# First group of a selective-scan stage: projections in four PSUM banks, weight scaling and statistics under the stage before, a later second half of dt

## What was changed

In the attention's last unit DVE now does the statistics of the first 14 row tiles, and POOL their powers, the tables and the scaling of win. The last two tiles' statistics follow in the scan stage. The factor 0.5 of wout goes into the matrices `half` and `diag`. In the first group each x pair has a PSUM bank of its own (in psA, which the scans use later), the second turn uses psP, the dt row has its own tile, the first two z pairs take slots 19 and 21, the copy of the B, C and dt rows stands before z's first tanh, and the last two z pairs and the second half of dt's softplus move past the start of the group's own slots.

```diff
@@ -256,6 +256,19 @@
...
+            mamba_powers(pool, c, w, range(0, KNOWN), 0)
+            pool.wait_ge(w["in"], 64)
+            skip = w["vec"][:, DC + EC * (KC + 3):DC + EC * (KC + 4)]
+            pool.tensor_scalar(w["half"][:], c["ident"][:], 0.5, None, ALU.mult).then_inc(w["tables_made"], 1)
+            pool.wait_ge(w["tables_made"], 1)
+            for k in range(EC):
+                ins = pool.tensor_scalar(w["diag"][:, k, :], w["half"][:], skip[:, k:k + 1], None, ALU.mult)
+            ins.then_inc(w["tables_made"], 1)
+            pool.wait_ge(w["win_in"], 16)
+            for k in range(DC):
+                ins = pool.tensor_scalar(w["win"][:, k, :], w["win"][:, k, :], w["vec"][:, k:k + 1], None, ALU.mult)
+            ins.then_inc(w["win_scaled"], 1)
+
@@ -397,6 +410,10 @@
...
+                    if not after and i in (2, 4, 6):
+                        if i > 2:
+                            dve.wait_ge(w["powers_made"], i // 2 - 1)
+                        mamba_norm(dve, link, w, statsout, range(0, KNOWN), i // 2 - 1)
 
...
+OFFSET = 6
+ZFIRST = [19, 21, SLOTS, SLOTS + 2]
...
+KNOWN = U - 2
+def mamba_norm(dve, link, w, statsin, units, step):
+
+    v = slice(units.start, units.stop)
+    mv, st = w["mv"], w["small"]
+    veps, rstd, rms, rr, gain, shift = (st[:, n, v] for n in range(6))
+    if step == 0:
+        for u in units:
+            ins = dve.bn_aggr(mv[:, u, :], statsin[:, u, :])
+        link(ins)
+        dve.tensor_scalar(veps, mv[:, v, 1], 1e-5, None, ALU.add).then_inc(w["sums_made"], 1)
+    if step == 1:
+        link(dve.tensor_tensor(rms, rstd, rstd, ALU.mult))
+        link(dve.tensor_tensor(rms, rms, mv[:, v, 1], ALU.mult))
+        dve.tensor_scalar(rms, rms, 1e-5, None, ALU.add).then_inc(w["sums_made"], 1)
+        dve.tensor_scalar(gain, rstd, 1.0, None, ALU.add)
+        link(dve.tensor_scalar(mv[:, v, 0], mv[:, v, 0], -1.0, None, ALU.mult))
+        dve.tensor_tensor(shift, rstd, mv[:, v, 0], ALU.mult)
+    if step == 2:
+        link(dve.tensor_tensor(rr, rr, rstd, ALU.mult))
+        link(dve.tensor_tensor(mv[:, v, 1], rr, mv[:, v, 0], ALU.mult))
+
+
+def mamba_powers(pool, c, w, units, n):
+
+    v = slice(units.start, units.stop)
+    st = w["small"]
+    for k in range(2):
+        pool.wait_ge(w["sums_made"], n + k + 1)
+        pool.tensor_tensor(st[:, 2 * k + 1, v], st[:, 2 * k, v], c["mhalf"][:, v], ALU.pow).then_inc(w["powers_made"], 1)
...
+        def bank(g, j):
+
+            if type(g) is int and g == 0:
+                return psA[:, j // 2].rearrange("p n b t -> p (n b t)")[:, j % 2 * 512:j % 2 * 512 + 512].rearrange("p (n t) -> p n t", n=PAIR)
+            return psP[:]
+
+        def turn(g, a):
+
+            if a and type(g) is int and g == 0:
+                return psP[:].rearrange("p n t -> p (n t)")
+            return psO[:]
...
+                if not first:
+                    wait(soft_made, 2 * g)
                 sp.dma_start(dtrow, ssm[2 * NS].partition_broadcast(P)).then_inc(dtrow_in, 16)
...
-            pool.wait_ge(sums_made, 1)
-            pool.tensor_tensor(rstd, veps, c["mhalf"][:, 0:U], ALU.pow).then_inc(powers_made, 1)
-            pool.wait_ge(sums_made, 2)
-            pool.tensor_tensor(rr, rms, c["mhalf"][:, 0:U], ALU.pow).then_inc(powers_made, 1)
-            pool.wait_ge(w["in"], 80)
-            for k in range(EC):
-                ins = pool.tensor_scalar(diag[:, k, :], c["ident"][:], skip[:, k:k + 1], None, ALU.mult)
-            ins.then_inc(tables_made, 1)
-            pool.tensor_scalar(w["wout"][:], w["wout"][:], 0.5, None, ALU.mult).then_inc(tables_made, 1)
+            mamba_powers(pool, c, w, range(KNOWN, U), 2)
...
-            for k in range(DC):
-                ins = dve.tensor_scalar(w["win"][:, k, :], w["win"][:, k, :], normw[:, k:k + 1], None, ALU.mult)
-            ins.then_inc(ready, 1)
...
                 first = type(g) is int and g < 2
+                first0 = type(g) is int and g == 0
                 if s - 2 in XSLOT:
                     convolve(g, XSLOT.index(s - 2))
-                if s - 2 in ZSLOT:
-                    finish_z(g, ZSLOT.index(s - 2), p, first)
-                if s in SSLOT:
-                    softplus(g, SSLOT.index(s))
+                if s - 2 in (ZFIRST if first0 else ZSLOT):
+                    finish_z(g, (ZFIRST if first0 else ZSLOT).index(s - 2), p, first)
+                if s == SSLOT[0]:
+                    softplus(g, 0)
+                if s == SSLOT[1] + (first0 and OFFSET):
+                    softplus(g, 1)
...
                 if s in CSLOT:
                     carry(g, CSLOT.index(s))
-                if s in ZSLOT:
-                    tanh_z(g, ZSLOT.index(s), first)
                 if s == PSLOT[1]:
                     act.wait_ge(xp_done, g + 1)
                     act.copy(xss, psO[0:2 * NS + 1, 0:TG]).then_inc(xss_made, 1)
+                if s in (ZFIRST if first else ZSLOT):
+                    tanh_z(g, (ZFIRST if first else ZSLOT).index(s), first)
                 for half in range(2):
-                    if s in DSLOT[half]:
-                        soften(g, half, DSLOT[half].index(s))
+                    if s - (first and half and OFFSET) in DSLOT[half]:
+                        soften(g, half, DSLOT[half].index(s - (first and half and OFFSET)))
...
+                    if type(g) is int and g == 0:
+                        prepare(g, s + SLOTS, p)
                     if after:
                         prepare(g + 1, s, 1 - p)
 
             norm(0, True)
-            act.wait_ge(ready, 3)
+            act.activation(decay[:], decay[:], ACT.Exp).then_inc(aexp_made, 1)
+            act.wait_ge(zeros_made, 2)
+            act.wait_ge(ready, 2)
             for s in range(SLOTS):
                 prepare(0, s, 0)
+            act.wait_ge(ready, 3)
             for s in range(LEAD):
                 decays(0, s)
             group(0, 0)
@@ -1176,7 +1224,7 @@
...
                     pe.wait_ge(yr_made, 2 * g + a + 1)
-                    if a:
+                    if a and not first:
                         pe.wait_ge(xnT_made, 2 * g + a)
                     elif not first:
                         pe.wait_ge(xss_made, g)
                     for m in range(DC):
...
-                    else:
+                    elif not first:
                         pe.wait_ge(u_made, NP * g + j)
-                    project_in(PAIR * j, 0)
-                    project_in(PAIR * j + 1, 1).then_inc(xt_done, 1)
+                    project_in(bank(g, j)[:, 0, :], PAIR * j)
+                    project_in(bank(g, j)[:, 1, :], PAIR * j + 1).then_inc(xt_done, 1)
...
-                    project_in(EC + PAIR * j, 0)
-                    project_in(EC + PAIR * j + 1, 1).then_inc(zt_done, 1)
+                    project_in(psP[:, 0, :], EC + PAIR * j)
+                    project_in(psP[:, 1, :], EC + PAIR * j + 1).then_inc(zt_done, 1)
...
+                    if type(g) is int and g == 0:
+                        prepare(g, s + SLOTS, p)
...
-            pe.wait_ge(ready, 3)
             for s in range(SLOTS):
+                if s == XSLOT[0]:
+                    pe.wait_ge(w["win_scaled"], 1)
                 prepare(0, s, 0)
-            pe.wait_ge(tables_made, 2)
+            pe.wait_ge(w["tables_made"], 2)
```

More of the change, by code:

```diff
@@ L279, in _ @@
                 for k in range(DC):
-                    w = wnat[n][:, k, :]
-                    link(dve.tensor_scalar(w, w, winv[:, n, k:k + 1], ROUND, ALU.mult, ALU.add))
+                    row = wnat[n][:, k, :]
+                    link(dve.tensor_scalar(row, row, winv[:, n, k:k + 1], ROUND, ALU.mult, ALU.add))
                 link(dve.tensor_scalar(wnat[n], wnat[n], ROUND + 127.0, ROUND - 127.0, ALU.min, ALU.max))
@@ L716, in mamba_tensors @@
         "decay": sb("decay", [P, EC, NS]), "vec": sb("vec", [P, DC + EC * (KC + 4)]),
-    }
-    w["in"] = ctx.enter_context(nc.semaphore("mamba_weights_in"))
+        "mv": sb("mv_mamba", [P, U, 2]), "small": sb("ln_small", [P, 6, U]),
+        "half": sb("half_ident", [P, P]), "diag": sb("diag_skip", [P, EC, P]),
+    }
+    for name in ("in", "win_in", "win_scaled", "tables_made", "sums_made", "powers_made"):
+        w[name] = ctx.enter_context(nc.semaphore("mamba_" + name))
     return w
 def load_win(sp, io, w):
-    sp.dma_start(w["win"][:], io["win"].rearrange("(c p) k -> p c k", p=P)).then_inc(w["in"], 16)
+    sp.dma_start(w["win"][:], io["win"].rearrange("(c p) k -> p c k", p=P)).then_inc(w["win_in"], 16)
+KNOWN = U - 2
[24 more added lines that the diff above has]
+        pool.tensor_tensor(st[:, 2 * k + 1, v], st[:, 2 * k, v], c["mhalf"][:, v], ALU.pow).then_inc(w["powers_made"], 1)
 def load_mamba(sp, io, w):
@@ L753, in mamba @@
         conv_b, dt_w, dt_b, skip = (vec[:, DC + EC * (KC + n):DC + EC * (KC + n + 1)] for n in range(4))
-        st = sb("ln_small", [P, 6, U])
-        veps, rstd, rms, rr, gain, shift = (st[:, n, :] for n in range(6))
```

(48 more changed lines are left out.)

## The program it belongs to

```
x = x + xattn(layernorm(x), ctx)          # 16 heads, 256 context rows
# Mamba layer on x' = layernorm(x); B=32, L=64, D=512, DI=1024, 16 states
xn = x' * rsqrt(mean(x'*x') + 1e-5) * norm_w
x_inner, z = split(xn @ in_proj_w.T)      # 1024 + 1024 columns
xc = silu(causal_conv(x_inner, 4 taps) + conv_b)
x_ssm = xc @ x_proj_w.T                   # B (16), C (16), dt (1)
dt = softplus(x_ssm[..., -1:] * dt_w + dt_b)
h = exp(dt * A) * h + dt * xc * B_t       # 64 steps, from zero
y = sum(h * C_t) + D_param * xc
x = x' + (y * silu(z)) @ out_proj_w.T
x = x + ffn(layernorm(x))
```

## Where the time went without the edit

| what | value |
|---|---|
| time, median of 3 (lowest to highest) | 2272.76 us (2265.86 to 2273.29) |
| profiled execution, its own time / its span | 2267.85 us / 2266.1 us |
| DVE busy in the span | 1700.7 us (75%) |
| PE / ACT / POOL busy in the span | 1881.4 / 1211.8 / 1104.4 us |
| first / second input projection pair (16 matmuls) in the first group | 6.38 / 5.42 us on PE |
| the same at full granted clock (first group's second z pair) | 3.72 us |
| copy into xpad, two scalings (ACT) / conv taps (DVE) / tanh (ACT) / uT (DVE), each pair | 0.59, 0.99 / 2.71 / 0.60 / 0.69 us |
| granted clock 790 to 810 / 820 to 830 us | 0.50 / 0.78 |
| POOL busy 790 to 820 us | 25.0 us |
| POOL hs, one slot of 128x1024 | 2.36 us on average |
| last unit of the attention: DVE's fourth / seventh row maximum begins | 765.05 / 774.57 us |
| last DVE instruction of the attention ends | 791.04 us |
| DVE busy 900 to 920 us | 19.07 of 20 us |

### One profiled run, no edit

How to read it: one execution, slowest core, us unless ns; L and a number is a source line. 1 busy time by engine, 2 the same in 40 slices (tenths; PEclk the granted TensorE clock), 3 DMA queues, 4 the chain that set the end, 5 groups by cost and what they waited for, 6 DMA issues and landing times. The chain is left out here.

```text
span 2266.1 us, 28343 instructions
## 1 busy us (share of the span) xinstructions
PE 1881.4 (83%) x8910; PEld 1438.1 (63%) x8910; DVE 1700.7 (75%) x2166; ACT 1211.8 (53%) x2613; POOL 1104.4 (49%) x567
## 2 busy tenths in 40 slices
PE   5889999899999745789898998989898864587777
PEld 4778888788878634676666766667766652244333
DVE  5564545645554523999999999999999995888885
ACT  2333333333334315676776758585766654666665
POOL 3221112212120044787787868788777971344442
PEclk9999999999999967999999999999999997789998
DMA  7000001000000102020110102020101304000000
GB/s 255 19 20 19 19 19 37 19 19 19 24 31 0 74 0 77 0 78 1 41 37 22 57 3 75 1 79 1 66 13 40 112 1 176 0 14 14 14 14 19
DMA packets 27422, 86.58 MB, mean 38 GB/s; under 512 B 4408, under 2 KB 5696, under 8 KB 23616
## 3 DMA queue, kind: packets, MB, share of 16 engines
q1 hardware_dynamic: 27328, 85.45, 10.6%
HBM read 80.98 MB, written 4.46 MB: 38 GB/s over the span
## 5 line engine op out<-in xcount | busy, mean ns | idle before, releaser
L1179 PE MATMUL psY<-hs,ident 128*128 128x256 f32 x2048 | 520.4, 403 | 122.4 <-DVE hs L968 63.4
L858 POOL TENSOR_TENSOR hs<-duT,bc 128x1024 f32<-128x1024 f32 x256 | 596.2, 2358 | 1.6 <-POOL duT L866 1.5
L1179 PEld LDWEIGHTS psY<-hs,ident 128*128 128x128 f32 x2048 | 401.1, 200 | 225.0 <-DVE hs L968 83.1
L960 DVE TENSOR_TENSOR_SCAN psA<-psA,hs 128x1024 f32<-128x1024 f32 x192 | 439.5, 2289 | 27.6 <-ACT psA L1056 24.7
L1056 ACT ACTIVATE psA<-dtT,decay 128x252 f32<-128x252 f32 x1024 | 423.7, 460 | 0.2
L347 DVE TENSOR_REDUCE nmax<-psS 128x2 f32<-128x512 f32 x128 | 88.4, 691 | 276.0 <-PE psS L582 275.5
L1201 PE MATMUL psP<-xnT,winT 128*128 128x256 f32 x1024 | 254.0, 405 | 27.2 <-DVE uT L947 17.4
L460 ACT ACTIVATE prob<-psS,nmax 128x256 f32<-128x256 f32 x256 | 107.5, 472 | 311.2 <-DVE nmax L347 311.2
L1201 PEld LDWEIGHTS psP<-xnT,winT 128*128 128x128 f32 x1024 | 208.7, 206 | 68.2 <-DVE uT L947 18.6
L874 POOL TENSOR_TENSOR hs<-hs,bc 128x1024 f32<-128x1024 f32 x64 | 157.5, 2461 | 188.5 <-DVE hs L960 188.4
L968 DVE TENSOR_TENSOR hs<-psA,bc 128x1024 f32<-128x1024 f32 x192 | 233.8, 1218 | 4.7
(11 more groups left out here) (221 smaller groups left out, 3274.2 us busy)
## 6 DMA issues: line engine op xcount, KB each, us to landing
bc<-ssm_rows SPq DMA_DIRECT2D x64, 512.0 KB, 3.7
ctx_raw<-in_ctxT SPq DMA_DIRECT2D x16, 1024.0 KB, 4.8
w_raw<-in_w SPq DMA_DIRECT2D x2, 4096.0 KB, 18.4
xres<-in_x SPq DMA_DIRECT2D x4, 1024.0 KB, 14.7
winT<-in_win SPq DMA_DIRECT2D x1, 4096.0 KB, 12.3
winT<-in_w SPq DMA_DIRECT2D x1, 4096.0 KB, 15.3
out_x<-out_row SPq DMA_DIRECT2D x16, 256.0 KB, 2.0
wkv_raw<-in_wkvT SPq DMA_DIRECT2D x2, 1024.0 KB, 10.2
```

The costliest lines, as they stand in the source:

```text
L858: pool.tensor_tensor(hs[:, s % RING], duT[:, s // 4, :].unsqueeze(1).to_broadcast([P, NQ, TG]), bc[:, 0, q * NQ:(q + 1) * NQ, :], ALU.mult ...
L960: dve.tensor_tensor_scan(b if s % 4 == POOLQ else a, a, b, 0.0, ALU.mult, ALU.add).then_inc(scan_made, 1)
L1179: ins = pe.matmul(psY[:, k % 2, 0:TG], c["ident"][:], hs[:, s % RING, n, :], start=False, stop=(s % 4 == 3 and n == NQ - 1))
```

## A guess before measuring

A single-step chain bounds the kernel until the first scan, then DVE. Opening the barrier later was included in first decays about 27 us earlier; less 2.6 and 3 to 6 us given back, net gain 19: 2253 us, range 2243 to 2265.

## On the chip

The edit saved 0.62% of the run time.

The changed kernel took 2256.90 us (median of 6, 2252.58 to 2259.54) against 2272.89 us (median of 6, 2264.22 to 2273.75). The ratio is 0.9938, with a 95% interval of 0.9919 to 0.9958: 16.0 us less by the medians, and 9.5 to 18.4 us by the interval.

The account below looks back on a forecast made before the run.

Parts of the forecast that it names:

- The main cause of the gain: First group's x projections: with a bank each, about 5 us a pair; u complete 15 us earlier than with 47.1 us.
- An earlier first scan moves the end: From the first scan on DVE is busy 19.07 of 20 us, so the end should move almost one for one.
- The scan stage opens near 808 us because POOL's scaling holds it: Attention's end: POOL's powers, diagonals and win scaling hold the barrier until near 808 instead of 791 us.
- the forecast's own terms, 776 + 8.57 + 21 to 22: POOL under the last unit: powers end near 776, diagonals take 8.57 us, win scaling another 21 to 22.
- its way to the slower side: POOL's scaling at half rate beside DVE: barrier near 829, gain gone, about 2276 us; chance of slower 0.03.
- u complete near 840.5: First group's x projections: 6.4 + 4 x 5 + 1.5 us from near 812, so u complete 15 us earlier.
- the rows of B, C and dt 21 us earlier: First group: these rows no longer stand behind z's first tanh and go out 21 us earlier than at 864.02.
- softplus from about 854: First group's preparation: the second z pair holds the softplus until about 854 us.
- first decays near 865: First group: no wait for dt's second half and last two z pairs; decays near 865 instead of 891.7, about 27 earlier.
- Given back in the first group, 2.6 us of moved work and 3 to 6 us of stalls where ACT's softplus and the late z pairs stand between decays: First group: 2.6 us of DVE work moved in, plus 3 to 6 us of stalls between decays, reduce the gain.
- a forecast of 5.6 to 8.6: First group's loss: 2.6 us of moved DVE work and 3 to 6 us of stalls between decays.
- The stall that was forecast: First group: ACT's softplus with table loads and late z pairs, sharing psP with next x, stall decays 3 to 6 us.

## Review

### Why the prediction was right, and which of its steps were not

The prediction was 2253 us in a range of 2243 to 2265, faster by 19 us. The kernel took 2256.9 us, 16.0 us less, so it was right in direction, size and range. The main cause of the gain is the one it named: the four x projections of the first group no longer wait for one another. With a bank each, u was complete 27.1 us after the first matmul instead of 47.1 us, and when all four went through one bank again, with the rest of the change kept, the kernel took 2277.0 us, 20 us more than with the banks and slower than before the change. That the size came so close is in part luck: the first decays came 29.5 us earlier and not 27, about twice as much as forecast was given back in the first group, and the two profiled executions differ by only 8.3 us.

**An earlier first scan moves the end: right.** With the weight scaling back on DVE the first scan came 14.4 us earlier than in the changed kernel, and so did the last gate of the stage. The reason is the one given: before the change DVE was busy for 25.5 of the 102 us in front of the first scan and for 949.3 of the 982 us behind it. But it holds one for one only where the order of work behind the first scan stays the same. Against the kernel before, whose order was another, the first scan came 28.9 us earlier and the last gate 8.1.

**The scan stage opens near 808 us because POOL's scaling holds it: right in the figure, wrong in the reason, and so by luck.** It opened at 810.8 instead of 791.3. POOL was done at 803.9, four microseconds ahead of the forecast, because the diagonals took 5.05 us and not 8.57 (in the kernel before they had run beside DVE's scaling of the weights) and because the forecast's own terms, 776 + 8.57 + 21 to 22, add up to 806 and not 808. What held the stage was DVE. Three scalings of 128 x 512 in its last quantisation, 0.49, 0.43 and 0.43 us before, took 5.73, 5.54 and 5.54 us beside POOL's instructions of 5.5 us, and a tensor_tensor took 3.04 instead of 0.69. Each of the three ended 0.28 us behind the end of one of those instructions. With POOL's scaling away they were back at 0.49, 0.43 and 0.43, and the stage opened at 792.9. With the same scaling on POOL in 16 pieces of 1.6 us they took 0.57, 0.79 and 0.84, and the stage opened when POOL was done, at 806.9. The prediction priced POOL's work by its own length and took DVE's rows as they stood without it; its way to the slower side had POOL slowed by DVE, and it was DVE that was slowed by POOL.

The Trainium skill, page "SBUF — State Buffer", section "SBUF: two separate sides", has a rule for it: VectorE and GpSimd share one port pair as an exclusive lock for the whole instruction, which VectorE needs in a two-port mode or with two inputs in SBUF. The trace with long pieces agrees in the main: the three scalings lasted until an instruction of POOL's had ended, and the reduction, at 0.69 us both times, did not wait. It does not agree for the tensor_tensor, which waited but ended 1.2 us before the instruction that ran beside it. With the pieces of 1.6 us two of the three steps again ended 0.3 us behind a piece, having lost only 0.1 and 0.4 us, since the piece beside them had 0.3 and 0.6 us left when they began; the step between them began and ended inside a piece and took 0.79 us. By the recorded starts and ends a block for the whole instruction would have held it longer, and here the measurement decides.

**The placement cost 10 us.** The kernel with DVE doing the scaling at the start of the scan stage, 4.87 us, took 2246.4 us, 10.5 us less than the change as it was made. The move saved 5 us of DVE's time at the seam and paid for it by holding the seam shut.

**u complete near 840.5, the rows of B, C and dt 21 us earlier, softplus from about 854, first decays near 865: right.** They came at 841.5, 21.4 us earlier, 851.9 and 862.2. The first scan was 28.9 us earlier.

**Given back in the first group, 2.6 us of moved work and 3 to 6 us of stalls where ACT's softplus and the late z pairs stand between decays: too small, since it missed the largest wait.** The lead of 28.9 us at the first scan was 12.1 us at the next group's first softplus addition: 16.8 us given back against a forecast of 5.6 to 8.6. Between the first and the seventh scan 13.0 of the 28.9 us were lost, 11.7 of them in one wait before the fifth. ACT was not busy then but idle for 13.0 us. Its next step, the turn of the following group, waited for the last z pair; PE did that pair's matmuls behind the sums of the second slot; and those waited for POOL's read-out, which stands behind six products in POOL's program. Two runs that left ACT's softplus as it was show it: with the last z pairs ahead of the scans the wait before the fifth scan vanished and one of 5.7 us was left, behind the same read-out; with the read-out two products earlier the wait fell to 5.6 us and the kernel took 2250.2 us. The stall that was forecast is there too, but later and by itself within the forecast's size: just behind the seventh scan DVE waits 3.20 us for a tanh that stands in ACT's program behind softplus steps and two table loads of 1.28 us. The kernel before has no such wait; no run took that softplus away, so its cause is read from the trace. The step that failed is pricing the late z pairs and the softplus by ACT's added work alone; most of the loss came from the order of three engines' programs, and it showed only once the scans no longer started late.

**The rest.** In the two profiles another 7.5 us of the lead go after the seventh scan, 4.0 of them in steady groups of 126.3 instead of 125.6 us. With ACT's order of copy and tanh put back there the groups took 125.8 us, but of the kernels with the new order some had 125.4 and 125.8 and others 126.2 and 126.3. This stays open. So does how much of the gap between the 8.3 us of the two profiled executions and the 16.0 us of the medians it makes up: only one execution of each kernel was profiled. And of the 28.9 us at the first scan, 14.6 are gained between u's completion and the first scan by the new order of the copy, the z pairs and the dt half; that part is read from the two profiles, and no run took it back alone.

### What to carry to other kernels

Work that is put on an idle GpSimd beside a VectorE chain is not free even if it ends in time: here long GpSimd instructions, 5.5 us each, made scalings of 0.4 us last as long as themselves. In 16 pieces of 1.6 us the same work made the three scalings 0.9 us longer in all, seen in one execution. Keep such instructions short, or keep them away from a chain that somebody waits for, and price the neighbour's instructions, not only the ones that are moved. And when a start-up phase is shortened by half, look at what each engine had been doing ahead in its shadow: the order of the programs behind it was tuned to the late start, and the first wait that opens is found by following it backwards through all engines, since the one that is waited for may itself be idle.

### What was not expected of the hardware

The effect runs both ways and depends on the length of the GpSimd instruction. GpSimd's eight diagonals took 8.57 us beside VectorE's scaling of the weights and 5.05 us without it; two of the eight took 2.53 and 2.54 us where the others took 0.6, and each ended 0.1 us behind the end of one of VectorE's four instructions, the second and the fourth. Its scaling of the weights took 22.00 us in four pieces and 25.40 us in sixteen, about what 5.05 us for eight pieces of 128 columns extrapolates to (0.63 us for 128 columns, 1.59 for 512, 5.50 for 2048 lie on one line), so it lost under 1 us to VectorE there: four of the sixteen pieces took 1.72 to 1.79 us, the others 1.56. How many of VectorE's three steps were caught differed between kernels with the same code at this place: two in some (the stage opened at 805.4, 808.0 and 809.7 us), three in others (810.8 and 812.2). Counted from the start of GpSimd's scaling, the stage opened 23.6 us later in each of the first and 28.9 us later in each of the others. In all of them the first step begins within 0.04 us of a change from one GpSimd piece to the next: where it took its usual 0.49 us, GpSimd's next piece took 5.68 or 5.69 us, and where it was caught (5.73 us), 5.43. So 5.3 us of the opening hang on which of the two engines comes first.
